# A macaron transformer layer: weight pieces, the place of W1's first chunks, and transposes moved to DMA

## What was changed

The weights are laid out on the host so that each piece of W1 or W2 is one run of 8 KB in each partition (before, 1 KB and 4 KB); w_q, w_k and w_v are laid out likewise, with w_k in two halves that have semaphores of their own. W1's first four pieces lie in the buffer of `h` instead of `big`, so that W2's first four pieces are loaded right behind W1. ScalarE takes the layer norm's four steps one at a time between the last sums, and issues the loads of the small constants. W2's scale and its first two roundings come before the last two evictions of the first FA.

Each `xm` tile is transposed by one DMA, issued by SP, straight to where the next stage reads it; TensorE's eight transposes, the PSUM tile between, and VectorE's copy (`put`) are gone, here and in the lists of steps (C0 to C3). A normalization waits for the DMA of two tiles earlier, and the stages that read the result wait for the DMAs. In attention the output products of even tiles now use `pA` and those of odd ones `pY`, and `outputs` waits for the two value tiles of its own row.

```diff
@@ -37,16 +37,16 @@
 
 
 
-QUERIES = "Q0 A0 Q1 A1 Q2 B0 Q3 C0 A2 Q4 B1 Q5 C1 A3 Q6 B2 Q7 C2 "
+QUERIES = "Q0 A0 Q1 A1 Q2 B0 Q3 A2 Q4 B1 Q5 A3 Q6 B2 Q7 "
 STEPS = (
-    QUERIES + "V0 B3 S0 S1 S2 S3 V1 C3 V2 V3 V4 V5 T0 V6 T1 V7 O0 T2 O1 T3 O2 O3",
-    QUERIES + "V0 B3 S0 S1 V1 C3 V2 S2 V3 S3 V4 V5 V6 T0 V7 T1 O0 T2 O1 T3 O2 O3",
-    QUERIES + "V0 B3 S0 V1 C3 S1 V2 V3 S2 V4 V5 S3 V6 T0 V7 T1 O0 T2 O1 T3 O2 O3",
-    QUERIES + "V0 B3 S0 V1 C3 V2 S1 V3 V4 S2 V5 V6 S3 T0 V7 T1 O0 T2 O1 T3 O2 O3",
+    QUERIES + "V0 B3 S0 S1 S2 S3 V1 V2 V3 V4 V5 T0 V6 T1 V7 O0 T2 O1 T3 O2 O3",
+    QUERIES + "V0 B3 S0 S1 V1 V2 S2 V3 S3 V4 V5 V6 T0 V7 T1 O0 T2 O1 T3 O2 O3",
+    QUERIES + "V0 B3 S0 V1 S1 V2 V3 S2 V4 V5 S3 V6 T0 V7 T1 O0 T2 O1 T3 O2 O3",
+    QUERIES + "V0 B3 S0 V1 V2 S1 V3 V4 S2 V5 V6 S3 T0 V7 T1 O0 T2 O1 T3 O2 O3",
 )
 
 LAST = ("Q0 Q1 Q2 Q3 Q4 Q5 Q6 Q7 V0 S0 V1 V2 S1 V3 V4 S2 V5 V6 S3 T0 V7 T1 "
-        "O0 A0 T2 O1 B0 A1 T3 C0 O2 B1 A2 C1 O3 A3 B2 C2 B3 C3")
+        "O0 A0 T2 B0 O1 A1 T3 B1 O2 A2 B2 O3 A3 B3")
 
 
...
@@ -79,11 +79,11 @@
     nc = bass.Bass("TRN2", target_bir_lowering=False, dynamic_dma_scratch_size=2048)
 
     x = nc.dram_tensor("x", [NSEQ * T, D], F32, kind="ExternalInput").ap()
-    w1t = nc.dram_tensor("w1t", [D, F], F32, kind="ExternalInput").ap()
-    w2t = nc.dram_tensor("w2t", [F, D], F32, kind="ExternalInput").ap()
-    wqT = nc.dram_tensor("wqT", [D, D], F32, kind="ExternalInput").ap()
-    wkT = nc.dram_tensor("wkT", [D, D], F32, kind="ExternalInput").ap()
-    wv = nc.dram_tensor("wv", [D, D], F32, kind="ExternalInput").ap()
+    w1t = nc.dram_tensor("w1t", [16, 128, 2048], F32, kind="ExternalInput").ap()
+    w2t = nc.dram_tensor("w2t", [16, 128, 2048], F32, kind="ExternalInput").ap()
+    wqT = nc.dram_tensor("wqT", [128, DC, D], F32, kind="ExternalInput").ap()
...
     def slot(s):
         return big[:, s * 2048:(s + 1) * 2048]
 
+    def w_slot(mat, j):
+
+        if mat == 0 and j < 4:
+            return hb_f[:, j * 2048:(j + 1) * 2048]
+        return slot(SLOT[j])
+
+    def w_sem(mat, j):
+        if mat == 0 and j < 4:
+            return dF[17 + j], 16
+        return dF[SLOT[j]], 32 if mat == 1 and j >= 4 else 16
+
     V0, K0, AV0, XB0, X1 = 0, 4 * 4096, 8 * 4096, 10 * 4096, 11 * 2048
 
...
 
 
     hb = SB("hb", [128, FC * 512], BF16)
+    hb_f = hb.bitcast(F32)
 
     def h_(fc, lo, hi):
         return hb[:, fc * 512 + lo:fc * 512 + hi]
...
@@ -271,28 +286,40 @@
             e.dma_start(out=X_(c, i), in_=x[(c * UT + i) * 128:(c * UT + i + 1) * 128, :]
                         ).then_inc(dX[x_sem(c, i)], 16)
 
+        def transpose(which, c, i):
+
+            n = LN[which, c] + i
+            lo = i * 128
+            if which == "LN1":
+                dst = xa[:, :, lo:lo + 128]
+            elif which == "LN2":
+                dst = K_all[:, :, place(c) * 512 + lo:place(c) * 512 + lo + 128]
+            else:
+                dst = XB_all[:, :, lo:lo + 128]
+            e.wait_ge(v_xm, n + 1)
+            e.dma_start(out=dst, in_=xm[:, n % 2, :], transpose=True).then_inc(dT[n % 2], 16)
+
         def load_w2(k, s):
-            e.dma_start(out=slot(s).rearrange("p (a d) -> p a d", a=2),
-                        in_=w2t[k * 256:(k + 1) * 256, :].rearrange("(a p) d -> p a d", p=128)
-                        ).then_inc(dF[s], 16)
+            e.dma_start(out=slot(s), in_=w2t[k]).then_inc(dF[s], 16)
 
         def load_av(src, h):
             e.dma_start(out=big_bf[:, AV0 + h * 4096:AV0 + (h + 1) * 4096],
                         in_=src[h].rearrange("p c d -> p (c d)")).then_inc(dAV[h], 16)
 
         def start():
-            for dst, src in ((id_sb, idm), (mask_sb, mask), (ones_sb, onesf), (b1_sb, b1r)):
-                e.dma_start(out=dst[:], in_=src).then_inc(dC, 16)
             for j in range(16):
                 if j == 8:
                     for i in range(UT):
                         load_x(0, i)
-                e.dma_start(out=slot(SLOT[j]).rearrange("p (c f) -> p c f", c=DC),
-                            in_=w1t[:, j * 256:(j + 1) * 256].rearrange("(c p) f -> p c f", p=128)
-                            ).then_inc(dF[SLOT[j]], 16)
+                e.dma_start(out=w_slot(0, j), in_=w1t[j]).then_inc(w_sem(0, j)[0], 16)
+            for i in range(UT):
+                transpose("LN1", 0, i)
+            for k in range(4):
+                load_w2(k, SLOT[k])
             for k in range(16):
                 e.wait_ge(s_q, k + 1)
-                load_w2(k, SLOT[k])
+                if k >= 4:
+                    load_w2(k, SLOT[k])
                 if k % 2 == 1:
                     fs = k // 2
                     e.dma_start(out=w1q[fs], in_=w1s[:, fs % 3]).then_inc(dS1[fs % 3], 16)
@@ -302,6 +329,8 @@
             e.wait_ge(s_q, 32)
             for i in range(UT):
                 load_x(1, i)
+            for i in range(UT):
+                transpose("LN2", 0, i)
 
         def store_a():
             for hf in range(2):
@@ -311,7 +340,12 @@
                 e.dma_start(out=a_d[hf].rearrange("p c d -> p (c d)"),
                             in_=big_bf[:, AV0 + hf * 4096:AV0 + (hf + 1) * 4096]).then_inc(dSA[hf], 16)
 
-        def ffn1(first):
+        def ffn1(kind, c):
+
+            if kind == "FA":
+                which, cc, hooks = "LN3", c - 1, c > 0
+            else:
+                which, cc, hooks = "LN2", c + 1, c + 1 < NU
             for fs in range(FS):
                 n = state["w1"]
                 A.skip(4)
@@ -326,9 +360,12 @@
                                 e.wait_ge(dS1[i], 16 * len([f for f in range(FS) if f % 3 == i]))
                     e.dma_start(out=w1s[:, m % 3], in_=w1q[m % FS]).then_inc(dW1[m % 3], 16)
                 state["w1"] += 1
+                if hooks and fs < UT:
+                    transpose(which, cc, fs)
 
         def attention(c):
 
+            which, cc = next_norm(c)
             for kind, n in steps(c):
                 if kind == "Q":
                     b, u = A.take()
@@ -343,10 +380,12 @@
                     if n % 4 == 3 and c + 1 < NU:
                         e.wait_ge(fullY[b], u)
                         load_av(a_d, n // 4)
+                elif kind == "B":
+                    transpose(which, cc, n)
                 elif kind == "S":
                     A.skip(place(c) + 1)
                 elif kind == "O":
-                    (Y, A)[n % 2].skip(2)
+                    (A, Y)[n % 2].skip(2)
 
         def ffn2(kind, c):
...
@@ -393,20 +432,10 @@
                 e.wait_ge(free[b], u - 1)
             return b, u
 
-        def transposes():
-            n = state["ln"]
-            state["ln"] += 1
-            b, u = open_bank(R, freeT)
-            e.wait_ge(v_xm, n + 1)
-            for k in range(DC):
-                m = e.transpose(pTb[b][:, k * 128:(k + 1) * 128], xm[:, n % 2, k * 128:(k + 1) * 128],
-                                id_sb[:])
-            m.then_inc(fullT[b], 1)
-
-        def transposed():
+        def transposed(which, c):
 
             for b in range(2):
-                e.wait_ge(freeT[b], R.used(b))
+                e.wait_ge(dT[b], 16 * ((LN[which, c] + UT) // 2))
 
         def gamma(mat):
             b, u = open_bank(Y, freeY)
...
@@ -420,33 +449,32 @@
 
         def product_a():
 
-            e.wait_ge(dG, 32)
+            e.wait_ge(dGQ, 16)
             state["a"] = []
             for n in range(16):
                 kb, hf = n % DC, n // DC
+                if kb == 0:
+                    e.wait_ge(dGK[hf], 16)
                 b, u = open_bank(A, freeA)
                 for dc in range(DC):
-                    m = e.matmul(pA[b][:], WQT[:, dc, kb * 128:(kb + 1) * 128],
-                                 WKT[:, dc, hf * 512:(hf + 1) * 512],
+                    m = e.matmul(pA[b][:], WQT[:, dc, kb * 128:(kb + 1) * 128], WKT[hf][:, dc, :],
                                  start=(dc == 0), stop=(dc == DC - 1))
                 m.then_inc(fullA[b], 1)
                 state["a"].append((b, u))
-                if n in (6, 8, 10, 12):
-                    transposes()
 
...
         def ffn1(kind, c):
             xin = (lambda ci: xa[:, ci, :]) if kind == "FA" else (lambda ci: XB_(ci, 0, 512))
-            hooks = (kind == "FA" and c > 0) or (kind == "FB" and c + 1 < NU)
             last = kind == "FB" and c == NU - 1
             if last:
 
-                late, late_u = (R.k - 1) % 2, R.used((R.k - 1) % 2)
-                e.wait_ge(freeT[1 - late], R.used(1 - late))
+                n0 = LN["LN3", c]
+                e.wait_ge(dT[0], 16 * ((n0 + UT) // 2))
+                e.wait_ge(dT[1], 16 * ((n0 + UT - 2) // 2))
                 n = state["w1"]
                 e.wait_ge(dW1[n % 3], 16 * len([m for m in range(FS, n + 1) if m % 3 == n % 3]))
                 for lo, hi in ((0, 384), (384, 512)):
                     if lo > 0:
-                        e.wait_ge(freeT[late], late_u)
```

(133 more changed lines are left out.)

## The computation

```python
def quantize(W):
    gamma = mean(abs(W))
    return clip(round(W / (gamma + 1e-5)), -1, 1)

def ffn(x, W1, b1, W2, b2):                 # W1 [4096, 1024], W2 [1024, 4096]
    h = relu(x @ quantize(W1).T + b1)
    return h @ quantize(W2).T + b2

def attention(x, w_q, w_k, w_v):            # causal, one head of width 1024
    q, k, v = x @ w_q, x @ w_k, x @ w_v
    return softmax(mask(q @ k.T / 32)) @ v

# x [16, 2048, 1024] f32
x = x + 0.5 * ffn(layernorm(x), W1, b1, W2, b2)
x = x + attention(layernorm(x), w_q, w_k, w_v)
x = x + 0.5 * ffn(layernorm(x), W1, b1, W2, b2)
```

## Baseline

| what | value |
|---|---|
| median of 3 runs | 2475.48 us (2474.65 to 2811.59) |
| profiled execution: its time; span of the slowest core | 2473.84 us; 2472.3 us |
| spans of the eight cores | 2465.2 to 2472.3 us |
| mean granted TensorE clock of the cores | 0.992 to 0.994 |
| busy: PE, DVE, ACT, POOL | 94%, 32%, 17%, 7% |
| chain that ended last: PE, DVE, DMA | 86%, 4%, 3% |
| DMA moved | 176.67 MB, mean 71 GB/s |

### Profiler output for the unedited kernel

How to read it: one execution, slowest core, us unless ns; L and a number is a source line. 1 busy time by engine, 2 the same in 40 slices (tenths; PEclk the granted TensorE clock), 3 DMA queues, 4 the chain that set the end, 5 groups by cost and what they waited for, 6 DMA issues and landing times.

```text
span 2472.3 us, 30151 instructions; the slowest of 8 cores (2465.2 to 2472.3 us)
## 1 busy us (share of the span) xinstructions
PE 2334.4 (94%) x11636; PEld 1093.0 (44%) x11636; DVE 782.4 (32%) x1274; ACT 421.1 (17%) x761; POOL 161.0 (7%) x75
## 2 busy tenths in 40 slices
PE   0679999999999999999999999999999999999899
PEld 0334444444444444444444444444444444444444
DVE  1672532234131531323313251314413333222320
ACT  3762210112010210102102020101201021010110
POOL 0020110011000110000100020001100101000000
PEclk9989999999999999999999999999999999999999
DMA  8858210132011210221102221112102211011010
GB/s 242 254 167 172 94 60 20 57 98 74 26 52 59 95 60 9 69 85 52 54 15 69 86 80 40 43 69 94 64 7 67 98 48 60 18 60 60 1 43 34
DMA packets 58265, 176.67 MB, mean 71 GB/s; under 512 B 4624, under 2 KB 23184, under 8 KB 54032
## 3 DMA queue, kind: packets, MB, share of 16 engines
q1 hardware_dynamic: 53968, 168.46, 20.7%
q0 software_dynamic: 4160, 6.29, 1.8%
HBM read 157.96 MB, written 25.17 MB: 74 GB/s over the span
## 4 chain that ended last, share of the span: by engine, by line
PE 86%; DVE 4%; issue 4%; DMA 3%; SPq 2%; ACT 1%; DVEq 0%; POOL 0%; ACTq 0%; POOLq 0%
PE pA L472 33%; PE pY L513 17%; PE pA L513 17%; PE pA L547 5%; PE pY L560 4%; PE pA L592 3%; PE pY L592 2%; PE pT L402 2%; DMA big<-w2t 2%; SPq L290 1%; PE pA L429 1%; PE pA L533 1%; DMA big<-wkT 1%; DVE xm L656 1%; DVE st L645 1%
## 5 line engine op out<-in xcount | busy, mean ns | idle before, releaser
L472 PE MATMUL pA<-xa,w1s 128*128 128x512 bf16 x2048 | 450.2, 380 | 5.5 <-ACT w1s L905 5.1
L472 PE MATMUL pA<-big,w1s 128*128 128x512 bf16 x2016 | 441.0, 379 | 0.0
L513 PE MATMUL pY<-big,hb 128*128 128x512 fp8e4 x1920 | 419.3, 379 | 0.0
L513 PE MATMUL pA<-big,hb 128*128 128x512 fp8e4 x1920 | 419.3, 379 | 0.0
L910 ACT ACTIVATE hb<-pA,b_sb 128x512 bf16<-128x512 f32 x240 | 164.9, 687 | 1153.2 <-PE pA L472 1141.2
L723 DVE TENSOR_SCALAR hb<-pA,b_sb 128x512 bf16<-128x512 f32 x240 | 180.2, 751 | 511.6 <-PE pA L472 504.3
L472 PEld LDWEIGHTS pA<-xa,w1s 128*128 128x128 fp8e4 x2048 | 199.3, 98 | 242.5 <-issue 9.4
L472 PEld LDWEIGHTS pA<-big,w1s 128*128 128x128 fp8e4 x2016 | 196.0, 98 | 231.0
L513 PEld LDWEIGHTS pA<-big,hb 128*128 128x128 bf16 x1920 | 187.9, 98 | 226.5
L513 PEld LDWEIGHTS pY<-big,hb 128*128 128x128 bf16 x1920 | 187.9, 98 | 226.5
L1012 POOL TENSOR_TENSOR big<-big,b2h 128x1024 f32<-128x1024 f32 x32 | 75.2, 2349 | 1133.3 <-DVE xm L656 1133.3
(11 more groups left out here) (69 smaller groups left out, 1322.9 us busy)
## 6 DMA issues: line engine op xcount, KB each, us to landing
w1s<-w1q SPq DMA_DIRECT2D x120, 512.0 KB, 3.3
big<-w1t SPq DMA_DIRECT2D x16, 1024.0 KB, 15.0
big<-w2t SPq DMA_DIRECT2D x16, 1024.0 KB, 11.8
big<-wv_d SPq DMA_DIRECT2D x16, 1024.0 KB, 5.4
big<-a_d SPq DMA_DIRECT2D x14, 1024.0 KB, 5.3
x<-x SPq DMA_DIRECT2D x16, 512.0 KB, 4.1
big<-x SPq DMA_DIRECT2D x16, 512.0 KB, 4.1
out<-x SPq DMA_DIRECT2D x16, 512.0 KB, 3.2
```

The costliest lines, as they stand in the source:

```text
L472: m = e.matmul(pA[b][:], w1s[:, n % 3, ci, (fc % 4) * 128:(fc % 4 + 1) * 128], xin(ci), start=(ci == 0), stop=(ci == DC - 1))
L513: m = e.matmul(ps[b][:], h_(fc, i * 128, (i + 1) * 128), W2_(fc, dh * 512, (dh + 1) * 512), start=(fc == 0), stop=(fc == FC - 1))
```

## On the chip

Change in run time: -3.4%.

The changed kernel takes 2390.81 us; its time is 0.9658 of the time before, with a 95% interval of 0.963 to 0.9686. That is 84.7 us less than 2475.48. The profiled execution took 2389.48 us, its slowest core had a span of 2387.9 us; before, these were 2473.84 and 2472.3 us. One of its four timed runs (2700.37 us), like two of the four before, had one half of the chip at a lower granted clock; the ratios and the profiles leave such runs out.

What follows compares the result with a forecast made beforehand. Bound by TensorE outside the first 250 us, and by loading, summing and rounding weights in the first 170 us. 2475 - 27 (start) - 50 (transposes and waits) + 3 (end) = 2401 us, range 2376 to 2455.

Steps and rivals of the forecast that it cites:

- start: Weights' loading, summing and rounding at the beginning: W1's and W2's scales ready earlier, wkT's load earlier too; 27 us gained.
- 56 tiles in feed-forward stages, half a microsecond each: Feed-forward stages: transposes leave TensorE, each having held it 0.45 to 0.62 us, counted as 0.5; 28 us gained.
- 28 tiles in the first seven attentions, with 6 us of waits: First seven attention stages: transposes leave TensorE at 0.5 us each, with some 6 us of waits for normalized tiles; 20 us.
- the last attention's four tiles, less 3 us lost at the end: Last attention and end: four tiles at 0.5 us each, against a few microseconds that may come back (+3); net -1 us.
- the price of a transposed tile in a feed-forward stage: Feed-forward stages: each tile's transposes hold TensorE's own order for 0.45 to 0.62 us, counted as 0.5 us.
- the transposes by DMA have their slack in other products: After the start: transposing DMAs are hidden behind TensorE's other products; only at the end may a few microseconds return (+3).
- W2 would follow almost without a gap at 331 GB/s: Start: W2 and stores of rounded W1, 21 MB, take 63 us behind W1; W2's scale near 130 instead of 154.57 us.
- the feared case: Attention: transposing DMAs of 15 us or more delay normalizations, then queries' evictions; seven stages lose 16 us each, 2513 us.

## Looking back

### Why the kernel became faster, and where the prediction's sum went wrong

**The main cause.** Most of the gain comes from the layer norm's transposes having left TensorE, which bounds the kernel. With the transposes moved to DMAs and the start left as it was, the profiled execution took 2405.70 us instead of 2473.84, 68.1 of the whole change's 84.4 us (75% of the gain by the ratios to the kernel before). In that run attention's output products also had their other banks and waited for their own row's value tiles only; the waits that went with these two edits are 7.9 us by the profile. Some 6 us more come from the load of wkT, for which TensorE no longer waits 4.6 us and then runs at half clock. So about 54 us, an estimate, are the transposes' own: their work and the waits in front of it. The rest of the whole gain belongs to the start.

**Direction and time came out, the parts did not.** 2401 us was forecast, between 2376 and 2455, and 2390.8 us measured. That it came so near is in part luck: three terms were smaller than forecast, 10 us in all, and one was 20.4 us larger. Gains in us, measured in the profiled executions:

| term | forecast | measured |
|---|---|---|
| start | 27 | 25.2 |
| 56 tiles in feed-forward stages, half a microsecond each | 28 | 25.4 |
| 28 tiles in the first seven attentions, with 6 us of waits | 20 | 14.4 |
| the last attention's four tiles, less 3 us lost at the end | -1 | 19.4 |
| sum | 74 | 84.4 |

**Right: the price of a transposed tile in a feed-forward stage.** Forecast: each tile holds TensorE for 0.45 to 0.62 us, counted as half a microsecond. The stage of 57.04 us became one of 55.25: four tiles' 1.79 us, 0.447 each, in all 14 stages that had them, which makes 25 us. The stage gets shorter by the transposes' own time and by no wait: before, TensorE's waits for normalized tiles all lay in attention and in the start.

**Wrong: the transposes by DMA have their slack in other products.** They were forecast to cost nothing, hidden behind TensorE's products. The transposed data came in time (3.3 us median from issue to landing for 64 of them, 4.7 us for the 32 that attention makes for the next first block, the start included), but the DMAs stood in another transfer's way. SyncE issues in the order of its program, and the load of w_v's operand in attention came to stand behind the first tile's transpose, which waits for its normalization and takes 1.22 us to issue; beside the transposes the load also lands later. On the slowest core TensorE waited 14.5 us in seven stages for a load that had cost it nothing before (median of the eight cores 10.8). With the load put ahead of the transpose the wait was 7.3 us on that run's slowest core (median 2.8), and the kernel took 2382.83 us instead of 2389.48 in the profiled executions. So the order of issue carries most of it. What is left goes with the later landing, in the median 4.9 us before the change and 6.1 us with the transposes beside the load, in either order. The Trainium skill, "DMA: Bandwidth & Descriptors", section "Issuing engines are not separate DMA queues", says that DMAs started by the scalar, sync or gpsimd engine run on the same 16 DMA engines and interleave. The trace agrees in so far as the load lands later beside the transposes; here SyncE issues both, so nothing tells whether another issuing engine would change that.

**Wrong: attention's own saving was too small.** With the 14.5 us given back, the first seven attention stages still became 14.4 us shorter, so 28.9 us were saved there, where half a microsecond a tile and some 6 us of waits had been forecast, 20 us. Before, TensorE was busy for 17.0 us with the 28 tiles' transposes (2.43 in each stage, where 14 had been counted for all) and waited 8.7 us for their normalized tiles. The forecast also left out a wait that the change removes, 6.2 us in these stages (7.3 before, 1.1 after): that of output products for copies of value tiles. They now wait for their own row's tiles only and have other banks; which of the two did it was not measured. One more cost came with the load: behind its longest wait, 3.6 us in the first attention, the granted clock fell (0.92 in the mean of that stage, 1.00 in the fifth, which has the same products), and TensorE was busy for 40.1 us instead of 37.6. Together 31.9 us saved and 17.1 us lost, near the 14.4 measured.

**Wrong by most: the end.** A loss of 3 us was forecast at the end, and the last attention's four tiles were counted like all others, at half a microsecond each. That is the step that failed by most: the stage became 19.4 us shorter. Its transposes were priced by their own duration, and the waits in front of them were left out. In the last attention TensorE's order put transposes in front of the next output product or of the next stage, and the normalization that they needed could begin only when the output before had been evicted. The waits of TensorE before, 2318 to 2360 us:

```profile
PE pT L402 <- DVE xm L656: 8.7, 3, 4.1
PE pT L402 <- DVE hb L790: 3.6, 1, 3.6
```

Three of the four are for the normalized tile, one is for VectorE's copy of `hb`; they make 12.3 us, up to 4.1 us at a time, and the granted clock fell to half in or behind them. Before, in the stretch from the first such wait to the last transposes (busy time of the engines, PEclk 0.80):

```profile
2322.00:2355.80 33.80, 21.52 (x112) 10.63 (x111) 16.06 (x28) 1.49 (x6) 8.07 (x4) 0.80 0.00 1
```

After, in the corresponding stretch (PEclk 1.00):

```profile
2250.00:2278.00 28.00, 25.39 (x137) 12.46 (x135) 16.67 (x33) 1.99 (x8) 9.38 (x4) 1.00 0.20 39
```

With the four tiles of this stage alone put back on TensorE, the stage grew again from 82.9 to 99.7 us: 10.7 us of waits, 3.2 us of transposes, and 2.9 us of other products, part of which ran at half clock. The end was not lengthened: the last feed-forward stage begins with the columns of three tiles while the last DMA is under way, and TensorE waits only 2.8 us for these DMAs in all.

**The start: nearly the right sum, from other parts.** Forecast were 27 us, measured 25.2 on the slowest cores (22.9 by the medians). W1's scale came at 65.4 us, where 65 to 68 had been expected, and the cause is the size of the pieces: with the old pieces and everything else new it came at 77.8 us. W2's scale was expected near 130 us and came at 138.2. The step that failed is that W2 would follow almost without a gap at 331 GB/s: it came at 281 to 306 GB/s and a DMA share of 0.93 and 0.92, and between 63.2 and 72.3 us the DMAs moved only 133 to 137 GB/s. W2's first four pieces did not start behind W1 either: SyncE had to issue the first layer norm's transposes before them, and got to them only at 67.7 us, 4.5 us after the chain's last W1 piece had landed at 63.2. SyncE's queue in the changed kernel (start us, us, operations):

```profile
45.37 22.26 SPq L300 DMA_TRANSPOSE xa<-xm  x4
67.69 3.41 SPq L303 DMA_DIRECT2D big<-w2t  x4
```

The transposes by DMA brought their part to the start: with them alone the first attention began 7.8 us earlier. Only 1.8 us of that are transposes gone from the product of w_q and w_k; most is the load of wkT, which no longer kept TensorE waiting (4.6 us before) and at half clock behind it. How the remaining 17.4 us are divided among the pieces, the place of W1's first chunks and W2's scale moved ahead of the last evictions was measured only for the pieces (13.1 us at the first attention's start).

**Right: the feared case did not come.** The fear was that transposing DMAs of 15 us or more hold up the normalization of two tiles later, and VectorE then TensorE. Their medians are 3.3 and 4.7 us; the longest, 18.7 us, is one of the start, issued while W1 was still arriving. The first half of the chain did come in small: in the seven attention stages VectorE's normalizations waited 12.8 us for such DMAs on the slowest core (6.0 to 12.8 on the eight). But no wait of TensorE for the evictions of queries shows behind it. With the load put ahead of the transpose one such wait, of 0.2 to 1.5 us, shows on seven of the cores.

### What to carry to other kernels

Work that is moved off the bounding engine gives back its own time where that engine never waited for it, and more where it stood in the engine's order in front of a result that was not ready: look for the waits just in front of the work, not only at its duration. A DMA that takes over such work needs a place in an issuing engine's order: put the loads that the bounding engine needs next ahead of any DMA that must itself wait. For weights streamed in from memory, long runs in each partition are worth their layout on the host (284 against 230 GB/s here).

### What the runs showed of the hardware

A DMA that transposes a 128x1024 bf16 tile from SBUF to SBUF occupies SyncE for 1.22 us and lands 3.0 us after issue at best; plain loads in the same queue, outside the start, take 0.32 to 0.52 us to issue. With the transposes alone moved to DMAs, the 96 of them raised the packets from 58,265 to 159,636, those under 512 B from 4,624 to 106,000, and the hardware queue's share of the DMA engines from 20.7% to 28.3%:

```profile
DMA packets 159636, 201.76 MB, mean 84 GB/s; under 512 B 106000, under 2 KB 124560, under 8 KB 155408
```

By these shares and spans the 25 MB that they add take some 6.7 us of the 16 engines a MB, where the 168 MB of the queue before took 3.0 us a MB (an estimate). In the whole change the packets are fewer, 139,620, as W1 and W2 come in longer ones.

The Trainium skill, "Advanced Engine Details and Errata", section "X-Bar Transpose (TRN2)", says that transpose DMAs are as fast as regular ones. The trace agrees only in part: 256 KB transposed land in a median of 3.3 us, where a plain load of 512 KB from memory takes 3.2 us; the issue takes two to four times as long, and the engines' time a MB is about twice as long by the estimate above.

TensorE's granted clock fell to 1.2 GHz three times within 35 us in the last attention before the change, for 6.8, 3.4 and 6.8 us, in or behind waits of up to 4.1 us, and stayed at 2.4 GHz there once the waits had gone. In the run with four tiles put back it fell again, three times, for 3.4 us or 6.8 us each.

At one and the same share of the DMA engines, 0.86, pieces of 1 KB moved 230 GB/s and pieces of 8 KB 284, a fifth less. The Trainium skill, "DMA: Bandwidth & Descriptors", section "Why small descriptors are slow (HBM only)", tells of a fixed cost for each packet; the direction agrees with these rows, the size of that cost was not measured here.
